# Re-ordering the first stage of a one-core attention and mixture kernel, with longer lags between its operations

## What was changed

The lags of most first-stage operations grow (the deepest from 5 to 7), and the order of the lists on VectorE, ScalarE and TensorE is another. GpSimd computes the Newton step one step later, and its split of h2 waits until the two norms of the same step are written. The statistics of VectorE wait in addition for the Newton step's and norms' readers of the pair before, and their small memsets write four columns instead of two.

```diff
--- before.py
+++ after.py
@@ -120,7 +120,7 @@
         bias_p = sb("bias_p", [P, 2])
         decay_row = sb("decay_row", [P, L])
 
-        tick = sb("tick", [P, 2])
+        tick = sb("tick", [P, 4])
         stat, mv = sb("stat", [P, 2, TILES, 6]), sb("mv", [P, 2, TILES, 2])
         rstd = sb("rstd", [P, 2, 6, TILES])
 
@@ -247,7 +247,7 @@
             v = t.rearrange("p (n m a j) -> p n m a j", m=1 << (k - 1 - q), a=2, j=1 << q)
             return v[:, :, :, 0, :], v[:, :, :, 1, :]
 
-        DEEPEST = 5
+        DEEPEST = 7
 
         def run_pairs(eng, stages):
 
@@ -264,7 +264,7 @@
             for t in range(PAIRS, PAIRS + DEEPEST):
                 step(t)
 
-        BEHIND = 3
+        BEHIND = 4
 
         def both_norms(i):
 
@@ -431,7 +431,7 @@
                 pool.wait_ge(gate_step, 2 * i + 2)
                 wait_pairs(pool, scan_step, i)
 
-                pool.wait_ge(rstd_ready, i + 2)
+                pool.wait_ge(rstd_ready, i + 3)
                 wait_pairs(pool, split_done, i - 2)
                 for h in range(2):
                     cut, rows = slice(h * L, (h + 1) * L), slice(h * N, (h + 1) * N)
@@ -443,12 +443,15 @@
             def split(i):
 
                 pool.wait_ge(h2_ready, i + 1)
+
+                pool.wait_ge(xn_ready[0], min(i + 6, PAIRS) if isinstance(i, int) else i + 6)
+                pool.wait_ge(xn_ready[1], min(i + 2, PAIRS) if isinstance(i, int) else i + 2)
                 nc.gpsimd.tensor_copy(pair_cols(h2_hi, i), h2[:]).then_inc(split_step, 1)
                 pool.wait_ge(split_step, i + 1)
                 nc.gpsimd.tensor_tensor(pair_cols(h2_lo, i), h2[:], pair_cols(h2_hi, i),
                                         ALU.subtract).then_inc(split_done, 1)
 
-            run_pairs(pool, ((split, 5), (scan_input, 2), (newton, 0, BEHIND)))
+            run_pairs(pool, ((split, 7), (scan_input, 4), (newton, 1, BEHIND)))
 
             def gate_up(i):
 
@@ -572,14 +575,16 @@
                     dve.wait_ge(x_in, 32 * i + 32)
                 else:
                     dve.wait_ge(resid_done, i + 1)
+                wait_pairs(dve, mv_ready[which], i)
                 v = pair_cols(xres, i).rearrange("p (t d) -> p t d", d=D)
-                V.memset(tick[:, 0:1], 0.0)
+                V.memset(tick[:, which:which + 1], 0.0)
                 for t in range(TILES):
                     V.bn_stats(stat[:, which, t, :], v[:, t, :]).then_inc(stat_step[which], 1)
 
             def token_stats(i, which):
                 dve.wait_ge(stat_step[which], (i + 1) * TILES)
-                V.memset(tick[:, 1:2], 0.0)
+                wait_pairs(dve, xn_ready[which], i)
+                V.memset(tick[:, 2 + which:3 + which], 0.0)
                 for t in range(TILES):
                     last = V.bn_aggr(mv[:, which, t, :], stat[:, which, t, :])
                 last.then_inc(mv_ready[which], 1)
@@ -642,10 +647,11 @@
                                 ALU.mult).then_inc(sc_ready, 1)
 
             run_pairs(dve, (
-                (lambda i: norm(i, 1, xn2, tr3_done), 4), (residual, 3), (lambda i: token_sums(i, 1), 3), (logits_max, 5),
-                (lambda i: token_stats(i, 1), 3), (lambda i: token_sums(i, 0), 0), (lambda i: token_stats(i, 0), 0),
-                (softmax_scale, 5), (prepare, 0), (softmax, 5), (scan, 2), (scan_output, 2), (clamp, 1),
-                (lambda i: norm(i, 0, xn1, tr1_done), 0), (gain_rows, 0), (router_rows, 1), (gate_wo, 1), (low_weights, 2)))
+                (lambda i: norm(i, 1, xn2, tr3_done), 6), (lambda i: norm(i, 0, xn1, tr1_done), 2), (logits_max, 7),
+                (residual, 5), (lambda i: token_sums(i, 1), 5), (lambda i: token_stats(i, 1), 5),
+                (lambda i: token_stats(i, 0), 1), (prepare, 1), (softmax_scale, 7), (softmax, 7),
+                (lambda i: token_sums(i, 0), 0), (scan, 4), (scan_output, 4), (clamp, 3),
+                (gain_rows, 2), (router_rows, 4), (gate_wo, 3), (low_weights, 3)))
 
 
             dve.wait_ge(s_ready, PAIRS)
@@ -999,8 +1005,8 @@
                 s.wait_ge(root_step, i + 1)
                 A(rstd[:, some, 1, :], rstd[:, some, 0, :], ACT.Exp, scale=-0.5).then_inc(guess_ready, 1)
 
-            run_pairs(s, ((gates_exp, 2), (affine1, 1), (gates_log, 2), (gates_out, 2), (softmax_exp, 5),
-                          (root_guess, 0, BEHIND), (affine2, 4), (keep_scores, 5), (take_u, 1), (take_over, 1), (high_weights, 1)))
+            run_pairs(s, ((affine1, 3), (take_over, 4), (gates_exp, 4), (gates_log, 4), (softmax_exp, 7), (affine2, 6),
+                          (root_guess, 1, BEHIND), (gates_out, 4), (keep_scores, 7), (take_u, 3), (high_weights, 2)))
 
 
             def up_and_gate(i):
@@ -1168,7 +1174,7 @@
                     last = T(t4_ps[:, p * P:(p + 1) * P], sc[:, 2 * p:2 * p + 2, :].rearrange("p t e -> p (t e)"), ident)
                 last.then_inc(tr4_done, 1)
 
-            run_pairs(pe, ((turn1, 1), (router, 5), (turn3, 4), (project, 1), (gain_products, 1), (turn4, 5), (attention_out, 2)))
+            run_pairs(pe, ((attention_out, 5), (turn3, 6), (project, 3), (gain_products, 3), (turn4, 7), (turn1, 2), (router, 6)))
 
 
             def chunk_w(t, k):
```

## The computation

```python
mod = (silu(c) @ wmod).reshape(32, 6, 1, -1)          # sa, ca, ga, sb, cb, gb
h = layernorm(x) * (1 + ca) + sa
conv = conv_b + sum(x_pad[:, k:k + L, :] * conv_w[k, 0] for k in range(4))   # of h
proj = conv @ Wp + bp
B_t, C_t, u = softplus(proj[..., :64]), tanh(proj[..., 64:]), h @ Ws + bs
state = decay * state + dt * B_t * u                   # a scan over the 256 tokens
x = x + ga * ((C_t * state) @ Wo + bo)
h = layernorm(x) * (1 + cb) + sb
router_scores = softmax(h @ Wr + br, axis=-1)          # 64 experts
```

```python
x = x + gb * (einsum('teh,ehd->td', silu(up) * gate * fs[:, :, None], Wdown) + fs @ bdown)
```

## The kernel as it stood

| | before |
|---|---|
| median of 3 runs | 944.28 us (941.15 to 944.39) |
| profiled execution | 943.94 us, its span 942.1 us |
| busy in the span | PE 762.6, DVE 816.9, ACT 588.3, POOL 649.1 us |

### One profiled run, no edit

One profiled execution on the slowest core, in us unless ns is written; L12 is line 12 of the kernel. 1 busy time (PEld: TensorE's weight loads), 2 busy tenths in 40 slices (PEclk: granted clock), 3 DMA queues, 4 the chain that ended last, 5 costly groups with the idle time before them and its releaser, 6 DMA issues.

```text
span 942.1 us, 15243 instructions
## 1 busy us (share of the span) xinstructions
PE 762.6 (81%) x3342; PEld 373.1 (40%) x3342; DVE 816.9 (87%) x1322; ACT 588.3 (62%) x1104; POOL 649.1 (69%) x653
## 2 busy tenths in 40 slices
PE   4778788859999999999999910001499999999998
PEld 2335454544444444444444400001244444454543
DVE  4878978859999999999999997997798888888874
ACT  2556676749999999999999910000244455455543
POOL 1335556538999999999999920000278888898986
PEclk9788988959999999999999965555599999999999
DMA  7210000003544444455555414900268998889840
GB/s 254 79 57 0 0 0 0 1 0 149 207 203 201 200 200 200 200 204 204 205 204 205 202 67 91 355 0 0 71 223 293 290 291 268 290 289 288 277 151 23
DMA packets 61663, 151.76 MB, mean 161 GB/s; under 512 B 6406, under 2 KB 27974, under 8 KB 61126
## 3 DMA queue, kind: packets, MB, share of 16 engines
q1 hardware_dynamic: 51062, 143.11, 42.4%
q10 hardware_dynamic: 10576, 8.38, 2.8%
HBM read 76.23 MB, written 71.30 MB: 157 GB/s over the span
## 4 chain that ended last, share of the span: by engine, by line
DVE 52%; PE 40%; issue 3%; ACT 2%; DMA 1%; ACTq 1%; DVEq 1%; POOL 0%; POOLq 0%; SPq 0%
DVE sort_a L682 9%; DVE high_banks L687 8%; DVE high_banks L685 8%; DVE sort_a L683 8%; PE low_banks L1125 7%; PE low_banks L1278 6%; PE high_banks L1250 6%; PE high_banks L1255 4%; PE high_banks L1257 4%; PE high_banks L1256 4%; DVE sort_c L594 3%; PE high_banks L1160 2%; DVE high_banks L695 1%; DVE high_banks L693 1%; DVE sort_a L690 1%
## 5 line engine op out<-in xcount | busy, mean ns | idle before, releaser
L307 POOL TENSOR_TENSOR sort_b<-sort_a,sort_b 128x512 f16<-128x512 f32 x192 | 226.8, 1209 | 162.0 <-ACT sort_b L1045 159.1
L460 POOL TENSOR_TENSOR h_ring<-h_ring,s_scan 128x512 f32<-128x512 f32 x256 | 325.0, 1277 | 15.0 <-ACT h_ring L1017 8.9
L1045 ACT ACTIVATE sort_b<-sort_a 128x512 f16<-128x512 f32 x192 | 113.9, 624 | 135.1 <-DVE sort_a L887 116.9
L1011 ACT ACTIVATE s_scan<-low_banks,par 128x512 f32<-128x512 f32 x256 | 175.9, 687 | 1.0
L1017 ACT ACTIVATE h_ring<-low_banks,par 128x512 f32<-128x512 f32 x256 | 176.0, 687 | 0.6
L1278 PE MATMUL low_banks<-sort_c,sel 128*128 (+1 forms) x256 | 98.4, 387 | 9.3 <-DVE sort_c L828 5.6
L1178 PE MATMUL low_banks<-h_hi,up_hi 128*128 (+1 forms) x256 | 97.4, 381 | 0.7 <-ACT scores L993 0.7
L1179 PE MATMUL low_banks<-h_lo,up_hi 128*128 (+1 forms) x256 | 97.3, 380 | 0.0
L1180 PE MATMUL low_banks<-h_hi,up_lo 128*128 (+1 forms) x256 | 97.3, 380 | 0.0
L1178 PE MATMUL low_banks<-h_hi,gate_hi 128*128 (+1 forms) x256 | 97.3, 380 | 0.0
L1179 PE MATMUL low_banks<-h_lo,gate_hi 128*128 (+1 forms) x256 | 97.3, 380 | 0.0
(11 more groups left out here) (240 smaller groups left out, 1392.7 us busy)
## 6 DMA issues: line engine op xcount, KB each, us to landing
gated_up<-h_ring SPq DMA_DIRECT2D x128, 512.0 KB, 2.6
h_ring<-gated_up SPq DMA_DIRECT2D x32, 512.0 KB, 4.4
h_hi<-gated_up SPq DMA_DIRECT2D x32, 512.0 KB, 4.9
h_lo<-gated_up SPq DMA_DIRECT2D x32, 512.0 KB, 4.8
xres<-in_x SPq DMA_DIRECT2D x32, 128.0 KB, 2.3
up_hi<-gated_up SPq DMA_DIRECT2D x8, 512.0 KB, 4.2
up_lo<-gated_up SPq DMA_DIRECT2D x8, 512.0 KB, 5.2
gate_hi<-gated_up SPq DMA_DIRECT2D x8, 512.0 KB, 5.4
```

Source lines behind the costliest of these rows:

```text
L307: ops.tensor_tensor(act_lo[:, k % RING, :], act[:, k % RING, :], act_hi[:, k % RING, :], ALU.subtract).then_inc(done, 1)
L460: nc.gpsimd.tensor_tensor(h, h, silu_up[:, k % 4, :], ALU.mult).then_inc(gated_up, 1)
L1011: A(silu_up[:, k % 4, :], bank[k % 2][:], ACT.Silu, bias=bup_c[:, k:k + 1], scale=1.0 / W_SCALE).then_inc(silu_done, 1)
```

## Expected

The prediction took a loop across engines, not one engine, to bound the steady first stage. Fifteen shorter steps give 15 us, added fill costs about 3 us, drain unchanged: net some 12 us, so 932 us, between 921 and 941.

## Timing with the edit

New time over old: 0.9886, so faster.

The changed kernel takes 932.53 us (median of 4 runs, 929.66 to 932.75) against 943.38 us of the kernel before (4 runs, 941.15 to 944.39). The ratio is 0.9886 with a 95% interval of 0.9869 to 0.9902: 1.1% faster, 10.85 us by the medians. The profiled execution took 929.66 us, the least of the four, with a span of 927.8 us; it lies 2.9 us under the median, so the two traces differ by 14.3 us in their spans where the medians differ by 10.9 us.

The account below looks back on a forecast made before the run.

Parts of the forecast that it names:

- The loop of the kernel before: First stage, steady part: projection, clamp, norms, transposes, modulation, next projection follow in one loop; a step takes 9.73 us.
- The new loop through GpSimd: First stage after the change: norms, split, scan input, Newton step, norms become the loop, estimated at about 9.1 us.
- TensorE's own work: First stage: TensorE's work put at some 8.8 us a step, nearly as long as the new loop.
- The need for both parts: First stage: norm, transpose and modulation leave the old loop, and the split's wait removes the 0.84 us norm stall.
- The steps average near 10.7 us with the long ones: First to last projection: average step before, with long and early steps; about 9.7 us expected after.
- Fifteen steps give 15 us: First stage, first to last projection: shorter steps were to save 15 us in all.
- The two added fill steps cost 3 us: Start of the first stage: two more fill steps were to cost about 3 us.
- The drain stays: End of the first stage: the drain was to stay as it is.
- The slower case: GpSimd's serial loop over 10.7 us with handovers, fill still 3 us: about 949 us; slower by over 0.5% given 0.06.

## Review

### Why the prediction was right, and which of its steps were not

The kernel before took 943.38 us and the changed one 932.53 us; 932 was predicted, in a range of 921 to 941. The sign and the size held, but two terms of the sum were mis-sized in opposite senses and one account of the mechanism was incomplete. That 932 came so near is in part luck, for the errors cancel, and the profiled executions, from which the steps below are read, lie 14.3 us apart in their spans where the medians lie 10.9 us apart.

**The main cause.** The sixteen pairs of the first stage pass in shorter steps. From the fifth projection to the last, eleven steps take 100.89 us instead of 113.29, and the later stages only start earlier. Two effects make it up. The common step fell from 9.73 to 9.34 us, because projection, clamp, norms with a stall of 0.84 us, transposes and modulation no longer follow each other in one loop. And TensorE's clock no longer falls in these steps: three of the eleven took about 12 us before, at a granted clock down to 0.50. Keeping TensorE busy with unused transposes, in the kernel before, held the clock at 1.00 and the steps at 9.74 us, and took the kernel from 941.35 to 937.7 us. With GpSimd's split waiting for the norms instead, in the kernel before, the clock held as well, the step was 9.23 us, and the kernel took 932.06 us. So of the 9.3 us that this wait gains, about two fifths are the clock and three fifths in the main the shorter steps; the sort on VectorE, which follows the first stage, starts at 211.6, 206.5 and 199.0 us in the three traces, in the same proportion. This split is an estimate: with the wait the fifth projection also comes 2.4 us earlier than with the transposes, and part of that may be the clock too. In the changed kernel the two were not separated. It is read the same way because its steps (9.34 us) and its clock (1.00 from 60 to 170 us) are nearly the same.

**The loop of the kernel before.** It was named rightly: projection, clamp, norms, transposes, modulation, projection. With the clock held it repeats in 9.74 us, the common step of the trace before. The transposes waited 1.77 us for the norms, and the split's wait, which takes only the stall out of the norms, shortened the step to 9.23 us.

**The new loop through GpSimd.** Norms, split, scan input, Newton step and norms again were estimated at about 9.1 us; the trace of after closes this loop in 9.33 us. One more product of 0.61 us in it, in the changed kernel, lengthened the step by 0.39 us; the median was 935.28 us. The bound was right, 0.2 us short. TensorE's own work, put at 8.8 us a step and so "nearly as long", was over-sized: where the clock was at 1.00 from 85 to 115 us it was busy 24.57 of 30 us before, 8.0 us a step, and 26.01 of 30 us after, 8.1 us a step.

**The need for both parts: incomplete.** The prediction told of the new order, which takes the norms out of the loop, and of the end of the stall as two parts of one gain. The runs show that either does it alone. The kernel before with nothing but the split's wait for the norms took 932.06 us; the new order and lags without this wait took 932.79 us, though one norm operation took up to 1.32 us for 0.34. With the order alone VectorE is busy for 97.08 of 100 us, at 9.17 us a step; with the wait it is GpSimd's loop, at 9.23 to 9.34 us. Behind the first bound lay the next, and taking both measures at once moves it no further.

**The clock: left inside an average.** "The steps average near 10.7 us with the long ones" counted the steps of 12 us without saying what made them. They were the lower clock: with the unused transposes, which leave every dependency as it was, they were gone. The Trainium skill (TensorE: Matmul & The Clock Gate, "What's actually happening") says that a hardware block sets the clock by how busy TensorE has been of late; the run with the unused transposes agrees, with 1.00 from 65 to 165 us and 3.65 us won. Which property of TensorE's pauses and work lets the clock fall stays open. The length of the pause alone does not settle it: the new order and lags without the split's wait had pauses up to 1.50 us and no fall in these steps, the changed kernel with the longer GpSimd chain had none over 1.00 us ahead of a fall to 0.66 from 125 to 130 us.

**Fifteen steps give 15 us: too little.** The fifteen intervals from the first to the last projection shrank from 160.9 to 142.5 us, by 18.4 us.

**The two added fill steps cost 3 us: mis-sized, and misconceived.** The first projection starts 5.8 us later, and yet the fifth starts at 67.4 us against 67.6. The delay is that ScalarE takes the first weight piece, whose load ends at 21.85 us, ahead of the first modulation. In the changed kernel with the weight pieces one step later the first projection started at 20.2 us, and the fifth again at 67.3. Fill and early steps are one quantity, no two terms: the early steps ended at nearly the same time in these three kernels. That time is no fixed floor, for the kernel before with the split's wait alone reached its fifth projection at 65.8 us. The surplus of 3.4 us in the steps and that of 2.8 us in the fill nearly cancel in the sum: 18.4 minus 5.8 is 12.6 us, where 12 was forecast.

**The drain stays: nearly.** It went from 30.7 to 29.2 us.

**The slower case.** It asked for a loop through GpSimd of over 10.7 us; the loop took 9.33 us. At 10.7 us, with 3 us of fill, the sum gives 947 us, and 949 us only at some 10.8.

### What to carry to other kernels

In a software pipeline look for the loops, sum each of them over one step, and add the busy time of each engine as one more bound; a change gives the distance to the next of these bounds, so two measures against the same loop need not add, as here, and the cheapest one (here a wait of two lines) may give it all. A steady stage in which one step in four is longer by a quarter asks for a look at the granted clock in narrow stretches: the average over the stage hides it, and unused work in TensorE's pauses is a quick test. Do not take a delay of the first item as a cost before it is seen whether the following items had to wait for something else anyway.

### What the runs showed of the hardware

- In the kernel before TensorE's clock fell in a stage in which its longest pauses, one in most steps, were 1.76 to 2.00 us: the granted clock was 0.50 from 75 to 80 us, 0.58 from 115 to 120 us and 0.67 from 155 to 160 us. With unused transposes in these pauses (none was then over 1.12 us) it stayed at 1.00 from 65 to 165 us, and so it did with the split's wait alone, where TensorE was busy 86.4 of 100 us against 85.87 before.
- GpSimd and VectorE block each other both ways, and a small operation can wait for a long one. A norm operation of 0.34 us took up to 1.32 us, and eight of them 3.57 instead of 2.14 us, with GpSimd's subtraction of 1.16 us beside them. A Newton operation of 128x8 that takes 0.20 us alone took 0.60 us beside VectorE's scan, and ended with it (128.64 and 128.65 us), and the next, beside the product of 128x256, took 0.45 us. The Trainium skill (SBUF — State Buffer, "Who interferes with whom") says that a VectorE instruction with two inputs in SBUF, as this product has, contends with a GpSimd instruction that reads SBUF, and that whoever starts first keeps the port while the other is blocked; the trace agrees, for the scan too, which itself took 1.08 us instead of 0.69 when GpSimd's product had started 0.08 us before it.
- In a loop that holds such blocked operations, added work can cost less than its own time: 0.61 us of it lengthened the chain by 0.40 us and the step by 0.39 us.
